# A six-layer decoder kernel: both last gates from raw sums, a third expert in F32R products, and a reordered sequence around them

## The diff under test

- First weights of the first routed expert (NS) are split as well, so all three experts that run for both tiles use three F32R products.
- Layer F: both tiles' gate logits come from raw sums. Tile 0's turned sum is opened, closed, copied by ScalarE and multiplied by the centred gate during layer E's attention. GpSimd computes six of tile 0's eight powers before the deviation of the norm of tile 1, the other two after it. The hidden blocks and the outputs of the two tiles are interleaved.
- Attention: the output sums of both tiles are opened before the probabilities are transposed, so the products with the values and the projections use start=False in that bank; the heads of tile 0 are turned by a matmul with the identity instead of a transpose.
- Layer A to B: one filler matmul goes, and tile 1's x is turned after tile 0's scores.
- Layer C to D: tile 0's deviation comes one activation later, its x is turned ahead of the last output of tile 1, tile 1's x is turned one step earlier. ScalarE masks 3 instead of 4 keys of tile 1 and GpSimd 5 instead of 4, with the biased residual of layer D between GpSimd's two masks.
- The exponential of layer C's gate comes one activation later.

```diff
 TOP_K = 2
+FIRST_EXPS = 6
 BUCKETS = 32
...
 EXPERT_COLS = 2 * F
-KEYS_ACT, MASK_SPLIT = 4, 3
+KEYS_ACT, MASK_SPLIT = (4, 3), 2
 KEYS_B_ACT, KEYS_B_DVE = range(0, 6), range(6, 8)
...
         base_e = sb("base_e", [P, T, NR])
-        w_hi, w_lo = (sb(n, [P, 2, F], F32R) for n in ("w_hi", "w_lo"))
+        w_hi, w_lo = (sb(n, [P, 3, F], F32R) for n in ("w_hi", "w_lo"))
         x_hi, x_lo = (sb(n, [P, N], F32R) for n in ("x_hi", "x_lo"))
-        minus_mean, gate_centred, turned_y = sb("minus_mean", [P, P]), sb("gate_centred", [P, NR]), sb("turned_y", [P, P])
+        minus_mean, gate_centred = sb("minus_mean", [P, P]), sb("gate_centred", [P, NR])
+        turned_y = sb("turned_y", [P, T, P])
...
-        logits_F = [ps_m[0][:, 0:NR], ps_s[1][1][:, P:P + NR]]
+        turned_bank = [ps_s[0][1], ps_s[1][1]]
+        logits_F = [bank_[:, P:P + NR] for bank_ in turned_bank]
...
         SHARED_SUM = NE + 2
-        SPLIT = (NS + 1, NS + 2)
+        SPLIT = (NS, NS + 1, NS + 2)
         SUMS = SHARED_SUM + NE
...
                         mm = pe.matmul(ps_m[t][batch(b), i * 2 * HV:(i + 1) * 2 * HV], probsT[:, t, i, batch(b)],
-                                       v_heads[lay.name][:, t * BT + b, i, :], start=True, stop=True)
+                                       v_heads[lay.name][:, t * BT + b, i, :], start=False, stop=True,
+                                       skip_group_check=True)
                 if half:
...
                 pe.wait_ge(s_heads, T + lay.tile(t))
-                pe.transpose(turned_heads[t], heads[:, t, :, :], ident).then_inc(s_headsT_mm, 1)
+                if t == 0:
+                    pe.matmul(turned_heads[t], heads[:, t, :, :], ident, start=False, stop=True,
+                              skip_group_check=True).then_inc(s_headsT_mm, 1)
+                else:
+                    pe.transpose(turned_heads[t], heads[:, t, :, :], ident).then_inc(s_headsT_mm, 1)
...
                 pe.wait_ge(s_headsT, lay.tile(t))
-                pe.matmul(y_sum[t], headsT[:, t, :], W(f"{lay.name}_wo"), start=False, stop=True).then_inc(s_y, 1)
+                pe.matmul(y_sum[t], headsT[:, t, :], W(f"{lay.name}_wo"), start=False, stop=True,
+                          skip_group_check=True).then_inc(s_y, 1)
...
                 source = xT[:, lay.norm, :] if lay is LAYER_E else xT_bias
-                pe.matmul(y_sum[t], source[:, tok(t)], ident, start=True, stop=False)
+                pe.matmul(y_sum[t], source[:, tok(t)], ident, start=True, stop=False, skip_group_check=True)
...
                 n = lay.norm + 1
+                open_out(lay, 0)
+                open_out(lay, 1)
                 turn_probs(lay, 0, 0)
                 turn_probs(lay, 0, 1)
+                if lay is LAYER_E:
+                    open_turned_sum(0)
                 attend(lay, 0, 0)
...
                 turn_last_probs(lay)
-                open_out(lay, 0)
                 project_out(lay, 0)
+                if lay is LAYER_E:
+                    turned_sum(0)
                 attend(lay, 1, 0)
...
                 else:
+                    gate_raw(0)
                     open_last(0)
                 turn_heads(lay, 1)
-                open_out(lay, 1)
                 if lay is LAYER_B:
...
                 if lay is LAYER_E:
-                    open_turned_sum()
+                    open_turned_sum(1)
                 turn_x(n, 0)
...
                 else:
-                    turned_sum()
-                    gate(1, 0)
-                    first_tile_F()
-            def gate(f, t):
-                pe.wait_ge(s_xT, normed(1 + 3 * f, t))
-                n, name = (NE, "C_gate") if f == 0 else (NR, "F_gate")
-                to = ps_gate[:, t * NE:(t + 1) * NE] if f == 0 else logits_F[t]
-                if f == 0:
-                    pe.wait_ge(s_pc, 16)
-                    pe.wait_ge(s_rows, 16)
-                    pe.matmul(to, ones, R("C_gate_bias"), start=True, stop=False)
-                pe.matmul(to, xT[:, 1 + 3 * f, tok(t)], W(name), start=f != 0, stop=True).then_inc(s_gate_mm, 1)
+                    turned_sum(1)
+            def gate(t):
+                pe.wait_ge(s_xT, normed(1, t))
+                to = ps_gate[:, t * NE:(t + 1) * NE]
+                pe.wait_ge(s_pc, 16)
+                pe.wait_ge(s_rows, 16)
+                pe.matmul(to, ones, R("C_gate_bias"), start=True, stop=False)
+                pe.matmul(to, xT[:, 1, tok(t)], W("C_gate"), start=False, stop=True).then_inc(s_gate_mm, 1)
...
-            def open_turned_sum():
-                pe.matmul(ps_s[1][1][:, 0:P], ident, xT[:, LAYER_E.norm, tok(1)], start=True, stop=False)
-            def turned_sum():
-                pe.matmul(ps_s[1][1][:, 0:P], W("E_wo"), headsT[:, 1, :], start=False, stop=True)\
+            def open_turned_sum(t):
+                pe.matmul(turned_bank[t][:, 0:P], ident, xT[:, LAYER_E.norm, tok(t)], start=True, stop=False)
+            def turned_sum(t):
+                pe.matmul(turned_bank[t][:, 0:P], W("E_wo"), headsT[:, t, :], start=False, stop=True)\
                     .then_inc(s_turned_sum_mm, 1)
-            def gate_raw():
-                pe.wait_ge(s_turned_sum, 1)
-                pe.matmul(logits_F[1], turned_y[:], gate_centred[:], start=True, stop=True).then_inc(s_gate_mm, 1)
+            def gate_raw(t):
+                pe.wait_ge(s_turned_sum, t + 1)
+                pe.matmul(logits_F[t], turned_y[:, t, :], gate_centred[:], start=True, stop=True)\
+                    .then_inc(s_gate_mm, 1)
...
                     if j == 5:
-                        gate(0, 0)
+                        gate(0)
                 turn_x(1, 1)
...
                     if j == 2:
-                        gate(0, 1)
+                        gate(1)
                 for j in range(APART, TOGETHER):
...
                         output(0, TOGETHER, 1)
-                for j in range(TOGETHER + 1, C_BLOCKS):
-                    output(0, j, 1)
-            def first_tile_F():
+                output(0, TOGETHER + 1, 1)
+                output(0, TOGETHER + 2, 1)
+                turn_x(2, 0)
+                output(0, TOGETHER + 3, 1)
+            def feed_forward_F():
                 for j in range(3):
+                    if j == 1:
+                        pe.wait_ge(s_gate, GATE_STEPS + 2)
                     hidden_half(1, j, 0)
                     if j == 1:
-                        gate_raw()
+                        gate_raw(1)
                 output(1, 0, 0)
...
                 turn_x(4, 1)
+                output(1, 1, 0)
+                output(1, 2, 0)
+                hidden_half(1, 0, 1)
+                hidden_half(1, 1, 1)
+                output(1, 3, 0)
+                hidden_half(1, 2, 1)
                 open_last(1)
-                for j in range(1, F_BLOCKS):
-                    output(1, j, 0)
-            def feed_forward_F():
-                for j in range(F_BLOCKS):
-                    hidden_half(1, j, 1)
+                hidden_half(1, 3, 1)
                 for j in range(F_BLOCKS):
...
             masks(LAYER_B, 0)
-            keep_busy(ps_t[0], 1)
             turn_x(0, 0)
             project(LAYER_B, 0)
-            turn_x(0, 1)
             scores(LAYER_B, 0, 0)
             scores(LAYER_B, 0, 1)
+            turn_x(0, 1)
             project(LAYER_B, 1)
...
-            turn_x(2, 0)
             open_rotated(0, 1)
...
             open_rotated(1, 0)
+            turn_x(2, 1)
             open_rotated(1, 1)
-            turn_x(2, 1)
             project_rotated(1, 0)
...
-            def take_turned_sum():
-                act.wait_ge(s_turned_sum_mm, 1)
-                act.copy(turned_y[:], ps_s[1][1][:, 0:P]).then_inc(s_turned_sum, 1)
+            def take_turned_sum(t):
+                act.wait_ge(s_turned_sum_mm, t + 1)
+                act.copy(turned_y[:, t, :], turned_bank[t][:, 0:P]).then_inc(s_turned_sum, 1)
...
                                           scale=A("half_mask")[:, i:i + 1])
-                if i == KEYS_ACT - 1:
+                if i == KEYS_ACT[t] - 1:
                     last.then_inc(s_kh_act, 1)
...
                 if lay is LAYER_E:
+                    take_turned_sum(0)
...
                     if lay is LAYER_E:
-                        take_turned_sum()
+                        take_turned_sum(1)
                     act.wait_ge(s_pc, 16)
...
                     activate(0, j, t=1)
-                take_gate()
                 for j in range(APART, TOGETHER):
                     activate(0, j)
+                    if j == APART:
+                        take_gate()
                 for t in range(T):
                     for j in range(TOGETHER, C_BLOCKS):
-                        if t and j == TOGETHER + 2:
+                        if t and j == TOGETHER + 3:
                             deviation(2, 0)
...
             take_q(LAYER_B, 0)
+            take_context_E()
             take_xT(0, 1)
-            take_context_E()
```

(48 more changed lines are left out.)

## What the kernel has to compute

```python
def reference(x, ctx_1024, mask, ...):
    # _layernorm: (x - mean) / sqrt(var + 1e-5), over the last axis
    x = _layernorm(x + _L0_attn_ref(x, ...))            # A: linear attention, 16 heads of 8
    x = _layernorm(x + _L0_xattn_ref(x, ctx, ctx, ...)) # B: causal cross attention
    x = _layernorm(x + _L0_ffn_ref(x, ...))             # C: 2 shared and 4 routed experts
    x = _layernorm(x + _L1_attn_ref(x, ...))            # D: causal self attention with rope
    x = _layernorm(x + _L1_xattn_ref(ctx, x, mask, ...))# E: cross attention, relative bias, key mask
    return _layernorm(x + _L1_ffn_ref(x, ...))          # F: expert 7 of 8, times its router weight

def _L0_ffn_ref(x, ...):                                # C
    weights = jax.nn.softmax(x @ gate_w + gate_b, axis=-1)
    topk_w, topk_i = jax.lax.top_k(weights, 2)
    sh = jax.nn.relu(jnp.einsum('bsd,ndf->bsnf', x, sw1) + sb1)
    shared = (jnp.einsum('bsnf,nfo->bsno', sh, sw2) + sb2).sum(axis=2) / 2
    rh = jax.nn.relu(jnp.einsum('bsd,edf->bsef', x, rw1) + rb1)
    eo = jnp.einsum('bsef,efo->bseo', rh, rw2) + rb2
    gathered = jnp.take_along_axis(eo, topk_i[..., None], axis=2)
    return shared + (gathered * topk_w[..., None]).sum(axis=2)

def _L1_xattn_ref(src, dst, mask, ...):                 # E
    q, k, v = dst @ Wq.T, src @ Wk.T, src @ Wv.T        # split into 16 heads
    scores = jnp.einsum('bqhd,bkhd->bhqk', q, k) + bias[None]
    attn = jax.nn.softmax(jnp.where(mask, scores, -1000000000.0), axis=-1)
    out = jnp.einsum('bhqk,bkhd->bqhd', attn, v).reshape(B, T_q, H * D_K)
    return out @ Wo.T

def _L1_ffn_ref(x, Wr, W1, b1, W2, b2):                 # F
    probs = jax.nn.softmax(xf @ Wr.T, axis=-1)
    h = jax.nn.gelu(xf @ W1[7] + b1[7], approximate=False)
    return (h @ W2[7] + b2[7]) * probs[:, 7:8]
```

## The kernel as it stood

| | |
|---|---|
| time, median of 3 runs | 87.67 us (87.4 to 89.67) |
| the profiled execution's own time | 87.95 us |
| its span, slowest core | 86.2 us (the 8 cores: 84.4 to 86.2) |
| granted TensorE clock of the cores | 0.987 to 0.996 |
| PE busy | 75.6 us (88%), 702 matmuls |
| DVE busy | 59.2 us (69%), 168 instructions |
| ACT busy | 51.6 us (60%), 137 instructions |
| POOL busy | 22.9 us (27%), 32 instructions |
| chain that ended last | PE 55%, DVE 21%, ACT 11%, issue 4%, POOL 3%, DMA 3% |

### Profiler output for the unedited kernel

One profiled execution on the slowest core, in us unless ns is written; L12 is line 12 of the kernel. 1 busy time (PEld: TensorE's weight loads), 2 busy tenths in 40 slices (PEclk: granted clock), 3 DMA queues, 4 the chain that ended last, 5 costly groups with the idle time before them and its releaser, 6 DMA issues.

```text
span 86.2 us, 1927 instructions; the slowest of 8 cores (84.4 to 86.2 us)
## 1 busy us (share of the span) xinstructions
PE 75.6 (88%) x702; PEld 58.4 (68%) x702; DVE 59.2 (69%) x168; ACT 51.6 (60%) x137; POOL 22.9 (27%) x32
## 2 busy tenths in 40 slices
PE   5899995969969999999999898889999899989910
PEld 2397653328749999999999796338773348879900
DVE  2213888698842899989506396998874998755770
ACT  4133666759438648756564524699856298837670
POOL 7310106400002029900000043699000000208820
PEclk9999999999999999999999999999999999999998
DMA  0889999999998100000000000000000000000002
GB/s 16 161 205 224 243 271 321 303 316 318 259 141 222 42 4 0 0 0 0 8 0 0 0 0 0 0 0 8 0 0 0 0 0 8 0 0 0 0 4 65
DMA packets 3197, 6.75 MB, mean 78 GB/s; under 512 B 370, under 2 KB 1779, under 8 KB 3188
## 3 DMA queue, kind: packets, MB, share of 16 engines
q1 hardware_dynamic: 2900, 6.44, 28.8%
q10 hardware_dynamic: 288, 0.20, 0.7%
HBM read 6.50 MB, written 0.13 MB: 77 GB/s over the span
## 4 chain that ended last, share of the span: by engine, by line
PE 55%; DVE 21%; ACT 11%; issue 4%; POOL 3%; DMA 3%; ACTq 0%
PE ps_s L643 7%; PE ps_m L498 5%; PE ps_s L609 5%; PE ps_m L643 4%; PE ps_s L457 4%; DMA row<-in_rows 3%; DVE row_max L1118 3%; ACT k_heads_D L849 3%; DVE stats L1058 2%; PE ps_t L471 2%; ACT probs L858 2%; PE ps_m L509 2%; PE ps_s L627 2%; PE ps_t L643 2%; POOL g_exp L1371 2%
## 5 line engine op out<-in xcount | busy, mean ns | idle before, releaser
L898 ACT ACTIVATE shifted<-ps_s,pc 128x128 f32<-128x128 f32 (+1 forms) x44 | 16.5, 395 | 8.9 <-PE ps_s L609 4.9
L1355 POOL TENSOR_TENSOR rstd<-var_eps,minus_half 128x1 f32<-128x1 f32 x6 | 3.4, 565 | 46.6 <-DVE var_eps L1066 46.6
L609 PE MATMUL ps_s<-xT,w_ff 128*128 128x128 f32 x64 | 11.3, 279 | 0.0
L609 PEld LDWEIGHTS ps_s<-xT,w_ff 128*128 128x128 f32 x64 | 9.1, 192 | 0.2 <-ACT shifted L898 0.2
L643 PE MATMUL ps_s<-w_ff,shifted 128*128 128x128 f32 x48 | 8.7, 282 | 0.0
L1118 DVE TENSOR_REDUCE row_max<-ps_s 128x16 f32<-128x1024 f32 x6 | 7.3, 1224 | 1.1 <-PE ps_s L457 0.9
L1132 DVE TENSOR_TENSOR shifted<-ps_s,row_max 128x512 f32<-128x512 f32 x12 | 7.7, 686 | 0.2
L643 PEld LDWEIGHTS ps_s<-w_ff,shifted 128*128 128x128 f32 x48 | 7.1, 191 | 0.2
L471 PEld LDWEIGHTS ps_t<-pa,probs 128*128 128x128 f32 x36 | 3.8, 140 | 4.5 <-ACT probs L858 4.3
L471 PE MATMUL ps_t<-pa,probs 128*128 128x128 f32 x36 | 5.7, 286 | 1.3 <-ACT probs L858 1.1
L858 ACT ACTIVATE probs<-shifted 128x512 f32<-128x512 f32 x9 | 5.5, 629 | 2.0 <-DVE shifted L1132 1.9
(11 more groups left out here) (210 smaller groups left out, 178.9 us busy)
## 6 DMA issues: line engine op xcount, KB each, us to landing
w_ff<-in_w_experts SPq DMA_DIRECT2D x7, 512.0 KB, 11.4
pc<-in_pack_c SPq DMA_DIRECT2D x1, 606.0 KB, 9.2
rel<-in_rel_table SPq DMA_DIRECT2D x2, 256.0 KB, 17.0
b<-in_b_rows SPq DMA_DIRECT2D x1, 448.0 KB, 17.2
pb<-in_pack_b SPq DMA_DIRECT2D x1, 289.5 KB, 4.7
pa<-in_pack_a SPq DMA_DIRECT2D x1, 140.0 KB, 3.6
pb<-in_pack_b SPq DMA_DIRECT2D x1, 128.5 KB, 3.8
xT<-in_xT SPq DMA_DIRECT2D x1, 128.0 KB, 2.8
```

The lines of the kernel that those rows point to most:

```text
L609: pe.matmul(h_bank[(mine - 1) % 3][:, tok(t)], w1(expert(f, j), j % FB), xT[:, 1 + 3 * f, tok(t)], start=True, stop=True).then_inc(s_mm1, 1)
L898: act.activation(h[:, k % RING, some], bank_[:, some], ACT.Relu if f == 0 else ACT.Gelu, bias=W("C_b1" if f == 0 else "F_b1")[:, j:j + 1]) ...
```

## Forecast, written ahead of the run

The prediction took a chain of dependent steps, 55% on TensorE at granted clock 0.99, as the bound. Terms of 0.3 + 0.3 + 0.4 + 0.4 + 0.3 = 1.7 us, 1.6 kept, gave 86.1 us, range 85.1 to 87.5.

## On the chip

The edit cost 1.3% of the run time.

The changed kernel takes 88.85 us (median of 4 runs, 88.41 to 89.19) against 87.67 us: 1.0128 times the time before, 95% interval 1.0071 to 1.0185. It is slower, by about 1.1 us, where 86.1 us had been forecast. The ratio is taken over the runs in which no die of the chip was in its slower state, so it is not quite the quotient of the two medians.

The account below looks back on a forecast made before the run.

Parts of the forecast that it names:

- the attention term: Attention layers B, D, E: opening the output sum leaves the chain, less a two-pass product for turning heads; 0.4 us gained.
- The gates and layer F: Tail: tile 0's gate powers start about 1.7 us earlier from the raw sum, last TensorE outputs 0.3 us earlier; 0.3 us gained.
- The third F32R expert: Two-tile expert: four hidden blocks at 0.36 instead of 0.43 us, with slack on VectorE for the split; 0.3 us gained.
- The start of B: Start of layer B: tile 0's scores no longer wait behind turning tile 1's x; about 0.3 us gained.
- The passage from C to D and the key masks: Entry to D: earlier transpositions and one ScalarE key mask less, 0.3 us each; 0.4 us counted, as GpSimd may bind.
- The strongest way to the other side: Late raw logits put 1.3 us of powers before tile 1's deviation, longer VectorE queue costs another microsecond; ends at 88.3 us.

## Afterwards

### Why the prediction was wrong

Stages are timed below by when VectorE starts the normalization of tile 0, in us after its first copy of the values in layer A: "the norm after B" stands for that start in layer B, on a core whose clock did not fall.

**The main cause.** The measured slowdown of 1.28% comes from opening the output sums of the attention layers before the probabilities are transposed. Put alone into the kernel before, it made it 2.1% slower (89.60 against 87.61 us); taken alone out of the changed kernel, it brought 88.85 us to 87.31, 0.5% faster than before. The prediction had it as a gain of 0.4 us. It works in two ways.

**First way, its place on TensorE.** I reasoned that the opening would leave the chain, because the chain had it at 0.22 us in its old place and TensorE would be waiting for the probabilities in the new one. For the kernel before that was right in part: between tile 1's scores and the transpositions TensorE waited 0.70 us in layer B and 0.43 in D, but 0.05 in E. Other parts of the same change took these waits away: with them in place and the sums opened late, nothing is left in B, 0.16 us in D and 0.06 in E. So the two openings became a link of 0.64 us in front of the transpositions, in each attention layer. Taking them back gave 0.51 us up to the norm after B, 0.35 in D and 0.36 in E, 1.2 us in all. The step that failed is thus the attention term, 0.4 us gained: it was wrong in sign, it took E for neutral, and it was taken as independent of the other moves. In the kernel before, with its waits, the early opening alone cost 0.15 us up to the norm after B, 0.15 in D and 0.37 in E. And the reordered start of B is worth 0.35 us with the sums opened late (the norm after B at 16.68 instead of 17.03 us) and nothing with them opened early (17.19, against 17.18 with the old start): in B it brings tile 1's scores and the probabilities together, and the openings then stand in the way.

**Second way, the clock.** The prediction took the granted clock of 0.99 as given. In the changed kernel 15 of 32 cores (4 runs) have a mean under 0.985; in 26 runs of the kernel before none has. In the profiled execution such a core runs at half clock for 3.4 us, from about 18.9 or 57 us after the first copy of the values in layer A, and ends about 1.5 us later. Ahead of the fall at 57 us TensorE was not idle: 3.06 us busy out of 3.40 on the slowest core. Ahead of one at 18.9 us it was busy for 2.60 of 3.41, and in the same stretch of the kernel before, which did not fall, for 2.60 of 3.40. But in these stretches of layers B and D it was doing 18-column products, transpositions and 8-column products, and the four full-width passes of the opened sums were gone from among them. An identity product of two passes, read by nobody, in each of their four places in layers B and D, with nothing else changed, brought the falls down to 4 cores of 80 and the ratio from 1.0128 to 1.0080. The early opening itself and start=False stayed in that kernel, so they do not by themselves bring the clock down so often. With the old start of layer B, 23 of 40 cores still fell. The two ratios differ by 0.5%, about 0.4 us, and not by 1.5: the time is that of the slowest core, and in the profiled execution the slowest core that did not fall, a late starter, already took 86.6 us against 87.1 for the slowest of all. The interval of the one ratio reaches into that of the other; the counts of fallen cores do not, so that the passes bring back the clock is shown, and how much time they bring back is not. Most of the loss is the place: with the fillers in and hardly a fall, the kernel still took 88.32 us, against 87.31 with the sums opened late.

Some falls stay unexplained. With the sums opened late 7 of 80 cores fell, and with the old gates and layer F as well 1 of 32, where the kernel before had none of 208. The one that was profiled fell at 9.0 us, ahead of all sums. What lets these fall is open; the filler that left the start of layer B was not put back with late sums.

The Trainium skill, "TensorE: Matmul & The Clock Gate", section "What's actually happening", has the two levels of 1.2 and 2.4 GHz, with a hardware monitor that sets them by how busy the engine has been; the traces agree with the levels, 1.0 and 0.5 of full. The Trainium skill's section "HAM oscillation — how this bites in real kernels" of the same page names idle gaps of TensorE as what brings the low level. Here the measurement differs, and decides: the engine was 90% busy by the profile just before it fell at 57 us.

**The gates and layer F.** I counted 0.3 us gained. With the sums opened late, going back to the old gates and layer F brought the end from 78.05 to 77.52 us after the first copy of the values in layer A (medians of the cores), and the time from 87.31 to 86.62 us, so this part loses 0.5 to 0.7. In E the loss is 0.24 us: tile 0's turned sum puts two links of 0.22 us on TensorE's chain. In F, tile 1's powers were indeed done about 0.7 us earlier counted from the norm after E (5.2 us after it against 5.9), as forecast. They gated nothing. The last outputs on TensorE, which I had expected 0.3 us earlier, start at the same distance from the norm (the eight of the last group at 5.4 us against 5.4). And the weighted sum of tile 1 starts 0.6 us after VectorE's last instruction began to produce its weight, with 0.38 us in which no engine of the profile was being waited for. What fills these 0.38 us is open; they are there in the changed kernel and with the sums alone opened late, and not with the old layer F. Whether the order of the tiles or the raw gate brings them was not tried apart.

**What was right.** The third F32R expert was forecast at 0.3 us: layer C between its norms got shorter by 0.33 us (the norm after B to tile 0's norm after C: 23.51 before, 23.18 changed), and TensorE waited nowhere for the longer splitting on VectorE. The expert was not tried apart from the small moves around it. The start of B was forecast at 0.3 and gave 0.35 with the sums opened late. The passage from C to D and the key masks were counted at 0.4; from the norm after C to that after D it was 15.68 us before and 15.00 with the sums opened late and the old layer F, so 0.7. GpSimd's mask of 1.27 us did become the link in front of tile 1's scores, as feared, and costs less than what ScalarE and the earlier transpositions give. These three parts together measured 0.9877 of the time before, 1.0 us less (86.62 against 87.65 us), as the sum had it; that this agrees so well is in part luck, as on a core without a fall they gain 1.3 us (78.69 to 77.36), the passage to D being under-counted by 0.3.

**The sum.** On a core that does not fall: 1.3 us gained by those three parts, 1.2 lost by the place of the sums, about 0.6 by the gates and layer F, so 0.5 us slower (78.69 to 79.17), and the falls of other cores on top. The strongest way to the other side that I named, late logits in front of the deviation and a longer VectorE queue in layer C, was not it: tile 1's deviation came about 0.1 us later counted from the norm after E, and layer C got faster.

### What to carry to other kernels

A wait of an in-order engine in the profile belongs to one place in its list: before moving work "into the idle time", look in the timeline whether the engine is idle at that very place, after all other moves of the same change. Taking full-width products out of a stretch of small ones is to be judged by the granted clock of all cores over several runs: here that let 15 cores of 32 fall, at about 1.5 us each, and fillers of two passes in the four places, 0.1 us in all, brought it to 4 of 80. And a composite change is best summed per stage, from norm to norm: here one part, with the falls that it brought, cost more than all the others gave.

### What the runs showed of the hardware

- TensorE's granted clock fell to half for 3.4 us on part of the cores of the changed kernel: in layers D and E after a stretch in which the engine was 90% busy by the profile, with small products; in layers B and C after one with 76%, the same share as in the kernel before, which did not fall there. The same kernel fell on some cores and not on others, 2 to 5 of 8 in a run.
- Four more 128-column F32 identity products, in two layers, cost about 0.1 us of an 88 us kernel and cut the falls from 47% of the cores (15 of 32) to 5% (4 of 80).
- A power on GpSimd over 1, 2, 6 and 8 columns took 0.55, 0.70, 1.33 and 1.64 us: splitting one between two places cost about 0.4 us more of the engine (1.33 + 0.70 against 1.64).
- In layer C, an F32R hidden block of three products took 0.36 us against 0.43 for the F32 one.
